# Two-layer graph kernel: the last two tiles in groups of one, the last tile's low parts first, and padded feature rows

**Profile.** The page is one execution under the profiler, slowest core; times in us unless marked ns, Lnnn a source line. Parts: engine busy times, 40 slices in busy tenths (PEclk is TensorE's granted clock), DMA queues, the critical chain, the costliest instruction groups (busy, mean ns, idle before and its releaser), DMA issues.

```text
span 564.3 us, 9417 instructions
## 1 busy us (share of the span) xinstructions
PE 549.2 (97%) x3406; PEld 496.0 (88%) x3406; DVE 365.7 (65%) x1449; ACT 352.7 (63%) x417; POOL 104.3 (18%) x114
## 2 busy tenths in 40 slices
PE   9999999999999999999999999999999999999990
PEld 8888888888888888888888999999999999999990
DVE  2898889867695949799788850056204564376566
ACT  3654656455655555576786774586556767588752
POOL 4740000000000000022397530031003020021111
PEclk9999999999999999999999999999999999999996
DMA  7969799979886876800015577868777777767770
GB/s 299 397 265 379 313 383 384 376 287 397 347 359 256 310 286 270 326 2 0 1 34 196 221 272 263 287 222 322 280 293 261 269 292 258 272 252 288 248 307 19
DMA packets 22862, 148.06 MB, mean 262 GB/s; under 512 B 2464, under 2 KB 3104, under 8 KB 6432
## 3 DMA queue, kind: packets, MB, share of 16 engines
q1 hardware_dynamic: 22528, 147.07, 68.3%
q10 hardware_dynamic: 288, 0.39, 0.3%
HBM read 143.26 MB, written 4.19 MB: 261 GB/s over the span
## 4 chain that ended last, share of the span: by engine, by line
PE 86%; DVE 9%; POOL 3%; issue 1%; ACT 0%; POOLq 0%; DVEq 0%; ACTq 0%
PE banks L429 37%; PE banks L453 16%; PE banks L455 16%; PE banks L474 5%; PE banks L475 5%; PE banks L413 5%; POOL feats L235 2%; DVE nodes L592 2%; DVE nodes L613 2%; DVE stats L585 1%; POOL mx_norm L221 1%; PE banks L494 1%; PE banks L512 1%; DVE moments L588 0%; DVE nodes L575 0%
## 5 line engine op out<-in xcount | busy, mean ns | idle before, releaser
L429 PE MATMUL banks<-feats,ring 128*128 128x512 f32 x1024 | 245.9, 398 | 0.0
L429 PEld LDWEIGHTS banks<-feats,ring 128*128 128x128 f32 x1024 | 191.5, 188 | 43.0
L453 PE MATMUL banks<-feats,ring 128*128 128x260 f32 x768 | 184.1, 284 | 0.6 <-DVE nodes L575 0.6
L455 PE MATMUL banks<-feats,ring 128*128 128x256 f32 x768 | 183.4, 281 | 0.0
L292 ACT ACTIVATE ring<-marks 128x2048 fp32r<-128x2048 uint8 x64 | 122.5, 1914 | 87.3 <-PE banks L429 85.5
L565 DVE TENSOR_SCALAR_CACHE_REDUCE marks<-raw 128x512 uint8<-128x512 f32 x256 | 159.5, 681 | 17.9 <-DMA raw<-in_adj_cols_dram 17.5
L292 ACT ACTIVATE ring<-raw 128x2048 fp32r<-128x2048 f32 x64 | 121.6, 1912 | 61.8 <-PE banks L455 55.0
L453 PEld LDWEIGHTS banks<-feats,ring 128*128 128x128 f32 x768 | 144.7, 188 | 0.9 <-DVE nodes L575 0.8
L455 PEld LDWEIGHTS banks<-feats,ring 128*128 128x128 f32 x768 | 144.8, 189 | 0.1
L763 DVE SCALAR_TENSOR_TENSOR x1T_sb<-wide 128x256 f32<-128x256 f32 x32 | 13.5, 422 | 77.9 <-ACT wide L339 77.7
L474 PE MATMUL banks<-feats,ring 128*128 128x260 f32 x256 | 61.3, 283 | 0.0
(11 more groups left out here) (123 smaller groups left out, 419.2 us busy)
## 6 DMA issues: line engine op xcount, KB each, us to landing
raw<-in_adj_cols_dram SPq DMA_DIRECT2D x112, 1024.0 KB, 5.0
raw<-in_adj_tail_dram SPq DMA_DIRECT2D x16, 1024.0 KB, 5.9
wide<-in_x_dram SPq DMA_DIRECT2D x4, 1024.0 KB, 7.1
wide<-in_x_cols_dram SPq DMA_DIRECT2D x7, 512.0 KB, 12.1
out_dram<-nodes SPq DMA_DIRECT2D x7, 512.0 KB, 8.9
wide<-in_x_cols_dram SPq DMA_DIRECT2D x2, 256.0 KB, 4.3
w_sb<-in_w_dram ACTq DMA_DIRECT2D x1, 256.0 KB, 3.7
w_sb<-in_w_dram SPq DMA_DIRECT2D x1, 256.0 KB, 5.2
```

Of the source, the lines that this page charges most:

```text
L429: last = pe.matmul(acc[:, i, :], ring[:, n % RING, c, i * P:(i + 1) * P], feats[:, C * q + c, 0:2 * F], start=(q == 0 and c == 0), stop=(q ...
L453: pe.matmul(acc[:, i, 0:G], columns, feats[:, t, F:FW], start=(t == 0), stop=False)
L455: last = pe.matmul(acc[:, i, 0:F], columns, feats[:, t, 0:F], start=False, stop=(t == T - 1))
```

**Old kernel.**

| what | before |
|---|---|
| median of 3 runs, us | 565.69 (565.58 to 566.27) |
| profiled execution: time, us | 566.07 |
| profiled execution: span, us | 564.3 |
| granted TensorE clock, share of full | 0.99 |
| PE busy, us (share of the span) | 549.2 (97%) |
| DVE busy | 365.7 (65%) |
| ACT busy | 352.7 (63%) |
| POOL busy | 104.3 (18%) |

**Computes.**

```python
def _layernorm(x, axis=-1, eps=1e-05):
    m = jnp.mean(x, axis=axis, keepdims=True)
    v = jnp.var(x, axis=axis, keepdims=True)
    return (x - m) / jnp.sqrt(v + eps)

# x [4096, 256], adj [4096, 4096] of zeros and ones, W [256, 256]; KAPPA = -1, EPS = 1e-10
def _L0_gnn_ref(input_features, adj, W, b):
    A = (adj != 0).astype(input_features.dtype)
    hidden = input_features @ W + b
    deg = jnp.sum(A, axis=0)
    return A @ hidden / deg[:, None]

def mobius_matvec(W, x):
    x_norm = _norm(x)
    mx = x @ W
    mx_norm = _norm(mx)
    res = _tan_k(mx_norm / x_norm * _artan_k(x_norm)) * (mx / mx_norm)
    return jnp.where(mx_norm <= EPS, 0.0, res)

def mobius_scalar_mul(r, x):
    x_norm = _norm(x)
    return _tan_k(r * _artan_k(x_norm)) * (x / x_norm)

def weighted_midpoint_lincomb(A, X):
    gamma = jnp.maximum(2.0 / (1.0 + KAPPA * jnp.sum(X * X, axis=-1, keepdims=True)), 1e-15)
    denom = _clamp_abs(A @ (gamma - 1.0))
    nom = A @ (gamma * X)
    two_mean = nom / denom
    sq = jnp.sum(two_mean * two_mean, axis=-1, keepdims=True)
    a_mean = two_mean / (1.0 + jnp.sqrt(jnp.maximum(1.0 + KAPPA * sq, EPS)))
    alpha = jnp.sum(A, axis=-1, keepdims=True)
    return mobius_scalar_mul(alpha, a_mean)

# logmap0(x) = _artan_k(|x|) * x / |x|, expmap0(u) = _tan_k(|u|) * u / |u|
# _L1_gnn_ref(x, adj, W): expmap0(relu(logmap0(weighted_midpoint_lincomb(adj, mobius_matvec(W, x)))))
x = _layernorm(x + _L0_gnn_ref(x, adj, L0_gnn_W, L0_gnn_b), axis=-1)
x = _layernorm(x + _L1_gnn_ref(x, adj, L1_gnn_W), axis=-1)
```

**Change tried.** The feature rows in SBUF become 528 elements long instead of 516 (2112 bytes instead of 2064); the padding is not multiplied. The last group of two tiles becomes two groups of one. The last tile is multiplied in two passes over its 32 blocks: first all low parts into one PSUM bank, which ScalarE copies out, then all high parts into another bank, which VectorE adds to the copy. `midpoint` is cut into functions (`squares`, `series`, `logarithm_of`, `tanh_of`, `factor_of`) whose steps are as before; for the last tile `signs_of_last` and `squares_of_last` stand in the place of `squares`. The order of VectorE's work at the end is written out. Between the layers all four additions of the last block stand ahead of `low_features(3)`, where two stood behind it.

```diff
-FW = 2 * F + 4
+FW = 2 * F + 16
...
-SECOND = [(0, 8), (8, 16), (16, 20), (20, 24), (24, 26), (26, 28), (28, 30), (30, 32)]
+SECOND = [(0, 8), (8, 16), (16, 20), (20, 24), (24, 26), (26, 28), (28, 30), (30, 31), (31, 32)]
+LAST = len(SECOND) - 1
...
+            def three_roots(g):
                 at = slice(*SECOND[g])
                 power(triple_roots[:, 0:2, at], triple[:, 0:2, at], halves[:, 0:2, at])
                 power(triple_roots[:, 2, at], triple[:, 2, at], halves[:, 2, at])
-                for part in parts_of(g):
-                    power(one["rstd"][:, part], one["variance"][:, part], exponents[:, 0, part])
+
+            def deviation(g):
+                at = slice(*SECOND[g])
+                power(one["rstd"][:, at], one["variance"][:, at], exponents[:, 0, at])
+
+            for g in range(LAST - 1):
+                three_roots(g)
+                deviation(g)
+            three_roots(LAST - 1)
+            three_roots(LAST)
+            deviation(LAST - 1)
+            deviation(LAST)
...
+                elif t == T - 1:
+                    act.wait_ge(low_done, 1)
...
-                    if m == end_of_tile(t) + 2:
+                    if m == min(end_of_tile(t) + 2, CHUNKS):
...
+            def last_tile():
+                i = C - 1
+                pe.wait_ge(ring_ready, 2 * CHUNKS)
+                pe.wait_ge(sums_stored, T - C)
+
+                def columns(t):
+                    by_tile = ring[:, (2 * CHUNKS - 2 + t // K) % RING, :, :].rearrange("p c w -> p (c w)")
+                    return by_tile[:, (t % K) * P:(t % K + 1) * P]
+
+                for t in range(T):
+                    last = pe.matmul(acc[:, i, 0:G], columns(t), feats[:, t, F:F + G],
+                                     start=(t == 0), stop=(t == T - 1))
+                last.then_inc(low_done, 1)
+                for t in range(T):
+                    last = pe.matmul(hi_of_last, columns(t), feats[:, t, 0:F], start=(t == 0), stop=(t == T - 1))
+                    if t % K == K - 1:
+                        last.then_inc(chunk_done, 1)
...
-            for m in range(TAIL * Q, CHUNKS):
+            for m in range(TAIL * Q, CHUNKS - 2):
                 chunk1_by_tile(m)
+            last_tile()
...
-            add_low(Q - 1, range(0, 2))
+            add_low(Q - 1)
             low_features(3)
-            add_low(Q - 1, range(2, C))
...
+            def series(at):
+                def c(n):
+                    return one[n][:, at]
+
+                roots_asked = ask_power()
+                link(dve.copy_predicated(c("neg_ss"), below[:, at], c("pos_ss")))
+                link(dve.tensor_scalar(triple[:, 2, at], c("neg_ss"), 1e-38, None, ALU.max))
+                part_asked = ask_power()
+                square = triple[:, 1, at]
+                dve.tensor_scalar(below[:, at], square, SERIES_BELOW * SERIES_BELOW, None, ALU.is_lt)
+                link(dve.tensor_scalar(c("v3"), square, HALF_SERIES[-1], None, ALU.mult))
+                for s in HALF_SERIES[-2:0:-1]:
+                    link(dve.scalar_tensor_tensor(out=c("v3"), in0=c("v3"), scalar=s, in1=square,
+                                                  op0=ALU.add, op1=ALU.mult))
+                return roots_asked, part_asked
...
+            def squares(g):
                 first, end = SECOND[g]
                 at = slice(first, end)
...
+                return series(at)
+
...
+            def logarithm_of(g, asked):
...
+            def tanh_of(g, asked, logarithm):
...
+            def factor_of(g, tanh):
+                at = slice(*SECOND[g])
                 dve.wait_ge(act_done, tanh)
-                link(dve.tensor_tensor(c("factor"), c("fun"), c("v2"), ALU.mult))
+                return begin(dve.tensor_tensor(one["factor"][:, at], one["fun"][:, at], one["v2"][:, at], ALU.mult))
+
+            def midpoint(g):
+                asked = squares(g)
+                logarithm = logarithm_of(g, asked)
+                tanh = tanh_of(g, asked, logarithm)
+                dve.wait_ge(step, factor_of(g, tanh))
...
+            def signs_of_last():
+                at = slice(T - 1, T)
+
+                def c(n):
+                    return one[n][:, at]
+
+                alpha = sums[:, at, F + 1]
+                dve.wait_ge(sums_stored, T)
+                link(dve.tensor_tensor(c("den"), sums[:, at, F], sums[:, at, F + 2], ALU.add))
+                positive = begin(dve.tensor_scalar(c("positive"), c("den"), 0.0, None, ALU.is_ge))
+                size = begin(dve.scalar_tensor_tensor(out=c("den_size"), in0=c("den"), scalar=-1.0, in1=c("den"),
+                                                      op0=ALU.mult, op1=ALU.max))
+                dve.scalar_tensor_tensor(out=c("alpha_size"), in0=alpha, scalar=-1.0, in1=alpha,
+                                         op0=ALU.mult, op1=ALU.max)
+                dve.wait_ge(step, positive)
+                sign = begin(dve.scalar_tensor_tensor(out=c("sign"), in0=alpha, scalar=0.0, in1=c("positive"),
+                                                      op0=ALU.is_ge, op1=ALU.is_equal))
+                dve.wait_ge(step, size)
+                link(dve.tensor_scalar(c("den_size"), c("den_size"), EPS, None, ALU.max))
+                size = begin(dve.reciprocal(c("inv_size"), c("den_size")))
+                dve.wait_ge(step, sign)
+                link(dve.tensor_scalar(below[:, at], c("sign"), 0.0, None, ALU.is_gt))
+                dve.tensor_scalar(c("sign"), c("sign"), 0.5, None, ALU.subtract)
+                dve.wait_ge(step, size)
+                link(dve.scalar_tensor_tensor(out=c("inv_square"), in0=c("inv_size"), scalar=-1.0, in1=c("inv_size"),
+                                              op0=ALU.mult, op1=ALU.mult))
+
+            def squares_of_last():
+                at = slice(T - 1, T)
+                dve.wait_ge(chunk_done, 2 * CHUNKS)
+                link(dve.tensor_tensor(sums[:, T - 1, 0:F], hi_of_last, sums[:, T - 1, 0:F], ALU.add))
+                positive_square(T - 1)
+                link(negative_square(T - 1))
+                link(dve.scalar_tensor_tensor(out=one["v2"][:, at], in0=one["pos_ss"][:, at],
+                                              scalar=one["neg_ss"][:, at], in1=one["inv_square"][:, at],
+                                              op0=ALU.add, op1=ALU.mult))
+                dve.tensor_scalar(triple[:, 1, at], one["v2"][:, at], -1.0, 4.0 * EPS * EPS, ALU.mult, ALU.max)\
+                    .then_inc(signs_ready, 1)
+                link(dve.tensor_scalar(triple[:, 0, at], one["v2"][:, at], 1.0, EPS, ALU.add, ALU.max))
+                return series(at)
+
+            def add_epsilon(t):
+                return dve.tensor_scalar(one["variance"][:, t:t + 1], moments[:, t, 1:2], LN_EPS, None, ALU.add)
+
+            for g in range(LAST - 2):
                 midpoint(g)
                 last_norm(g, mapped(g))
+            pair, t, u = LAST - 2, T - 2, T - 1
+            midpoint(pair)
+            pair_asked = mapped(pair)
+            asked = squares(LAST - 1)
+            last_norm(pair, pair_asked)
+            logarithm = logarithm_of(LAST - 1, asked)
+            tanh = tanh_of(LAST - 1, asked, logarithm)
+            signs_of_last()
+            asked = squares_of_last()
+            logarithm = logarithm_of(LAST, asked)
+            last_tanh = tanh_of(LAST, asked, logarithm)
+            dve.wait_ge(step, factor_of(LAST - 1, tanh))
+            link(residual1(t))
+            stats_t = begin(dve.bn_stats(stats[:, t, :], nodes[:, t, :]))
+            factor = factor_of(LAST, last_tanh)
+            dve.wait_ge(step, stats_t)
+            moments_t = begin(dve.bn_aggr(moments[:, t, :], stats[:, t, :]))
+            dve.wait_ge(step, factor)
+            residual = begin(residual1(u))
+            dve.wait_ge(step, moments_t)
+            variance = begin(add_epsilon(t))
+            dve.wait_ge(step, residual)
+            stats_u = begin(dve.bn_stats(stats[:, u, :], nodes[:, u, :]))
+            dve.wait_ge(step, variance)
+            asked_t = ask_power()
+            dve.wait_ge(step, stats_u)
+            link(dve.bn_aggr(moments[:, u, :], stats[:, u, :]))
+            link(add_epsilon(u))
+            asked_u = ask_power()
+            last_norm(LAST - 1, asked_t)
+            last_norm(LAST, asked_u)
```

More of the change, by code:

```diff
@@ L83, in adj_resnorm @@
             "mx_square", "mx_norm", "scale", "gamma1", "den", "den_size", "inv_size", "alpha_size", "positive",
-            "sign", "reduced", "gap", "both", "pull", "pulled", "reach", "factor", "variance", "rstd", "warm")}
+            "inv_square", "sign", "reduced", "gap", "both", "pull", "pulled", "reach", "factor", "variance", "rstd", "warm")}
         xT = wide[:, 0:T * F].rearrange("p (q c k i) -> p q c k i", q=Q, c=C, k=KT)
@@ L95, in adj_resnorm @@
         p_dense = banks[:, C + 2:C + 4, :]
+        hi_of_last = p_rows[:, 0, 0:F]
```

(68 more changed lines are left out.)

**Predicted.** TensorE was taken to set the pace up to its last matmul at about 551 us, VectorE the end behind it. The later power (+3.2) and the removed wait (-0.6) gave +2.6 us: 568.3 us, range 566.8 to 569.8.

**After the run.** Change in run time: +0.22%.

| what | before | after |
|---|---|---|
| median, us (22 runs each) | 566.21 | 566.84 |
| ratio, 95% interval | 1 | 1.0022 (1.0013 to 1.0030) |
| profiled execution: time, us | 566.07 | 566.65 |
| profiled execution: span, us | 564.3 | 564.7 |
| end of the last matmul, us (its start and its length added) | 550.94 | 548.25 |

What follows compares the result with a forecast made beforehand.

Steps and rivals of the forecast that it cites:

- Two chains on one engine, the power of the last tile asked for 3.2 us later: VectorE behind the last matmul: one chain per tile in order, so the power is asked for at 557.1 instead of 553.88.
- Multiplying the last tile's low parts first buys nothing: Last tile: VectorE reaches its high parts at about 555.2, over 4 us after TensorE made them; no gain.
- From there to the end all is as before: After the last tile's power is asked for: same chain; one tile instead of two offsets the extra factor and residual.
- Moving two additions up gives 0.6 us: Between the layers: two additions ahead of the low features end TensorE's 0.6 us mid-kernel wait; everything behind starts that much earlier.
- Longer rows do nothing: Row padding: no gain counted; the little-weighted other case was 1% of about 490 us of matmuls, 4.9 us, giving 563.4 us.

**Why the prediction was right in its direction and too high in its number.**

The forecast was 568.3 us in a range of 566.8 to 569.8, slower by over 0.2% as the likely outcome. The kernel took 566.84 us, 0.04 us inside the range, and the ratio of 1.0022 has an interval that begins at 1.0013, under 0.2%. That the number still held is luck: of the 2.6 us foreseen, 0.6 (by the medians) to 1.2 (by the ratio) came, and the forecast had started from 565.69 us for the kernel before, which took 566.21 beside the changed one.

The change is slower because behind the last matmul it gives VectorE, which works in order, a second chain of short steps and more steps for the last tile (+3.1 us). It is only about 1 us slower because the longer feature rows make the second layer's matmuls faster (-1.95 us in the trace, -2.2 by the times), which the prediction had put aside.

- **Two chains on one engine, the power of the last tile asked for 3.2 us later: right.** From the last matmul to the step behind that power it is 6.11 us instead of 2.94, 3.17 more. The parts fit as well: the chain of the tile before the last takes 7.3 us including the pair's norms (7.46 foreseen), the last tile's signs 1.16 (1.3), its addition and squares to the step 1.89 (1.9). With the padding and the moved additions but the last two tiles still in one group, 13.36 us follow the last matmul, as before; with all of the change they are 16.45.
- **Multiplying the last tile's low parts first buys nothing: right.** VectorE comes to the last high parts 552.47 - 548.25 = 4.2 us after TensorE has made them, without an idle wait of more than 0.16 us on the way. With the groups of one kept and the last tile multiplied in the plain way, 15.74 us follow the last matmul, 0.7 less: of the 3.1 us, 2.4 are the second chain's and 0.7 the low-first pass's. A head start for the last tile is worth something only if the engine that is to use it is free, and the new chain of the tile before had taken the 2.74 us in which it used to wait.
- **From there to the end all is as before: right**, 10.34 us instead of 10.42.
- **Moving two additions up gives 0.6 us: mis-sized, it measured 0.1 to 0.3.** The wait was read rightly and the move does take it away. But TensorE then comes earlier to the last features, which VectorE and GpSimd make at their own speed, and waits there: a gap of 0.31 to 0.72 us between the starts of two matmuls stands at 331 us in the traces of all four kernels with the move, and in none of the four without. From the first chunk to the last matmul it took 517.2 us with the short rows and the rest of the change, against 517.49 before, and 515.40 with all of the change, against 515.54 with the padding alone. In one trace with padding and move it even took 516.9, for the matmuls went slower behind the gap. In the medians it does not show: 563.72 us with padding and move, 563.80 with the padding alone. The prediction looked at the wait that ended and not at the next meeting of the two engines.
- **Longer rows do nothing: wrong, this is the step that failed.** With the padding alone the kernel took 563.80 us against 566.25, ratio 0.9961 (0.9949 to 0.9974): 0.39% of 566, or 2.2 us. From about 321.5 us to the last one its matmuls went at 118.34 ns instead of 119.36 before, at a granted clock of 1.00 in both, and 1919 of them make 1.95 us of it. An unused buffer that moved all the others as far, with the rows as they were, changed nothing (565.63 against 565.66), so it is the length of the rows. 2080 bytes did nothing (566.22 against 566.25), 2112 did. The prediction had named this way and priced it at 4.9 us, 1% of about 490 us of matmuls; it was 0.8 to 0.9%, and of the second layer's matmuls alone, for the first layer's took 245.9 us before and 246.0 after.
- **Why the wrong step looked safe.** The rows of 2064 bytes begin at 0, 16, 32 and 48 bytes past a multiple of 64 from the buffer's start, in turn, so a row that begins well should show a quicker pair of matmuls in the old trace. It does not: from 340 to 470 us, over 136 or 137 blocks of each kind, the starts lie 238.8, 238.7, 238.8 and 237.9 ns apart, where the changed kernel needs 236.7. To infer from this that unaligned rows cost nothing was wrong: of the three lengths tried, only the one with which all rows begin at a multiple of 64 had the quicker pace. How the one depends on the other is not shown here.

The sum with the measured terms: +3.1 for the tail and -2.1 for TensorE from its first chunk to its last matmul (517.49 to 515.40) make +1.0 us, where the medians differ by 0.63 and the ratio of 1.0022 is 1.2 us. The forecast of +2.6 was 3.2 - 0.6: one term right, one that came to 0.3 at most, and one left out.

Steps of one element take VectorE mostly 0.14 to 0.16 us here, and 256 elements 0.42, so splitting a group of two in two nearly doubles the time of its chain: for one tile it took 7.3 us, 6.6 without the norms that stand in it, and for the pair before 6.7 (551.47 to 558.20). The Trainium skill gives for an fp32 addition, on the page "VectorE: DVE Perf Modes", section "The TRN2 errata — SBUF-src ops pay a fixed extra latency per instruction", (N + 151)/0.96 ns: an estimate by it is 158 ns for one element and 424 for 256, and the trace agrees (0.16 and 0.42 us).

**What to carry to other kernels.**

Before work is split to start it earlier, look whether the in-order engine that is to do it is free then: here the split filled the idle time with a second chain of the same length and pushed the last one 3.2 us back. A wait that is taken away moves the waiting engine on to its next meeting with the same partner; follow it there before the gain is booked. And the length of a row that two thousand matmuls read is worth one trial of its own: it gave nearly all that this change gained.

**What was not expected of the hardware.**

The matmuls of the second layer (260 and 256 columns, fp32r, alternating) have more than one steady pace at the same granted clock of 1.00: 118.3 ns with rows of 2112 bytes, 119.3 with 2064 and 119.5 with 2080, measured between 420 and 480 us.

A padded kernel can change its pace within an execution, and in the four traces it does so only across a stop. In two traces it was 118.3 ns up to a gap at 331 us (0.69 and 0.72 us between two starts) and 119.2 from there to the end; in the changed kernel's trace the gap was 0.31 us and the pace stayed, as this timeline of TensorE shows.

```profile
331.83 0.28 PE L464 MATMUL banks<-feats,ring 128*128 128x256 f32 x1
332.14 0.36 PE L462 MATMUL banks<-feats,ring 128*128 128x260 f32 x1
332.34 0.28 PE L464 MATMUL banks<-feats,ring 128*128 128x256 f32 x1
```

It goes the other way too. With the padding alone TensorE stopped for the additions at 302.7 us, went at 119.15 ns from 304 to 313 us, and at 118.33 from 323 us to the end, behind several short stops between 314 and 321:

```profile
302.67 0.28 PE L455 MATMUL banks<-feats,ring 128*128 128x256 f32 x1
303.52 0.39 PE L453 MATMUL banks<-feats,ring 128*128 128x260 f32 x1 [0.57 <-DVE nodes L575]
```

With padding and moved additions it was 119.15 ns from 304 to 313 us as well, with no wait ahead of it there. So the slower pace need not follow a long wait, and what picks one of the two paces is open; no run tried it by itself. From the gap at 331 us to the end the slower pace costs about 1.5 us (some 1820 matmuls, 0.8 ns each). This fits the times: the executions of the kernel with padding and moved additions lie between 563.4 and 565.3 us, and five of the 22 of the changed kernel at 568.0 to 568.7 where most are at 566.5 to 567.3.

On the page "SBUF — State Buffer", in the section "Door 1: The DMA port swizzle (why `[64,N]` ≈ `[32,N]`)", the Trainium skill speaks of lines of 16 bytes in SBUF, where an access that crosses to a new line pays. All three row lengths are multiples of 16, so by that rule alone they would be equal; the measurement differs and decides.
